# Feed-forward in tiles of 128 tokens, h turned on TensorE, ternary weights made in attention's last step

## The diff under test

The feed-forward goes tile by tile, 128 tokens each, in 37 slots written out instead of a loop over chunks. The up product now has a tile of x as the stationary operand and 512 columns of the weights as the moving one, so h comes out with tokens on partitions; TensorE turns each tile of h (8 transposes of 128 x 128), and the split reads the turned h from PSUM. In a slot TensorE turns the h of the tile before, makes the up product of this tile, perhaps a half projection and a turning of x or of attention's output, and the down product of four tiles earlier. VectorE takes the sum of squares along the free axis, which removes GpSimd and the product by ones from the phase. The attention output is turned straight from g.att, without the DMA to a staging tile. The weights, out_w and the bias are loaded to g.v once the last V of attention is staged; VectorE makes them ternary and adds the bias to x in attention's last step, with one product by ones among TensorE's scores there.

```diff
+WEIGHTS_SCALED = 12
...
+            if r == WEIGHTS_SCALED and i == PAIRS:
+                ring.append(("alpha", 0))
...
+                sp.wait_ge(v_in, HEADS + START)
+                for dst, src in ((g.up32, g.up_t.rearrange("(k p) n -> p k n", p=P)),
+                                 (g.dn32, g.down_t.rearrange("(k p) n -> p k n", p=P)),
+                                 (g.ow32, g.out_w.rearrange("(k p) n -> p k n", p=P)),
+                                 (g.ob, g.out_b.rearrange("(o n) -> o n", o=1).broadcast_to([P, D]))):
+                    sp.dma_start(dst, src).then_inc(w_in, 16)
...
+                def weights_absum():
+                    dve.wait_ge(w_in, 64 + START)
+                    for n, w in enumerate((g.up32, g.dn32)):
+                        dve.tensor_reduce(absum[:, n:n + 1], w, AX.XY, ALU.add, apply_absolute_value=True)\
+                           .then_inc(absummed, 1)
+
+                def weights_to_ternary():
+                    dve.wait_ge(al_ps, 1 + START)
+                    dve.tensor_scalar(alpha[:, :], bank(("alpha", 0))[:, 0:2], 1.0 / (D * FF), 0.5, ALU.mult, ALU.mult)\
+                       .then_inc(al_read, 1)
+                    dve.wait_ge(al_read, 1 + START)
+                    dve.tensor_scalar(alpha_neg[:, :], alpha[:, :], -1.0, None, ALU.mult).then_inc(al_read, 1)
+                    dve.wait_ge(al_read, 2 + START)
+                    for n, (w, ternary) in enumerate(((g.up32, g.up), (g.dn32, g.dn))):
+                        below = g.below.rearrange("p (k n) -> p k n", n=w.shape[2])
+                        dve.tensor_scalar(below, w, alpha_neg[:, n:n + 1], None, ALU.is_lt).then_inc(compared, 1)
+                        dve.wait_ge(compared, 2 * n + 1 + START)
+                        dve.scalar_tensor_tensor(out=ternary[:, :, :], in0=w, scalar=alpha[:, n:n + 1], in1=below,
+                                                 op0=ALU.is_gt, op1=ALU.subtract).then_inc(compared, 1)
+                        dve.wait_ge(compared, 2 * n + 2 + START)
+
+                def output_bias():
+                    for c in range(CHUNKS):
+                        xs = g.x[:, c * TPC:(c + 1) * TPC, :]
+                        dve.tensor_tensor(xs, xs, g.ob.rearrange("p (o n) -> p o n", o=1).broadcast_to([P, TPC, D]),
+                                          ALU.add).then_inc(biased, 1)
...
+                        if i == PAIRS and r == 4:
+                            weights_absum()
+                            weights_to_ternary()
+                            output_bias()
...
+                        if r == WEIGHTS_SCALED and i == PAIRS:
+                            pe.wait_ge(absummed, 3 + START)
+                            bank_is_free(("alpha", 0))
+                            pe.matmul(bank(("alpha", 0))[:, 0:2], all_ones[:, :], absum[:, :], start=True, stop=True)\
+                              .then_inc(al_ps, 1)
...
+LAG = 4
+SLOTS = TILES + LAG + 1
+
+
+def ring_of_sums():
+
+    ring = [("project", a, half) for a in range(2) for half in range(2)]
+    for s in range(SLOTS):
+        if s % TPC >= 2 and s // TPC + 2 < CHUNKS:
+            ring.append(("project", s // TPC + 2, s % TPC - 2))
+        if 0 <= s - LAG < TILES:
+            ring.append(("down", s - LAG))
+    return ring
...
-        att_st = sb("att_st", [P, TPC, D])
-        ones = sb("ffn_ones", [P, P])
...
-                with sp.Fori(1, CHUNKS) as a:
-                    stage(a)
...
-                with pool.Fori(0, CHUNKS - 2) as b:
-                    squares(b)
-                    add_bias(b + 2)
...
+        OF_H, OF_SPLIT = 3, 4
...
+                def turn_attention(a):
+                    pe.wait_ge(at_lo, min(a, 1) + START)
+                    if a >= 2:
+                        pe.wait_ge(xt_lo, a - 1 + START)
+                    for k in range(KD):
+                        for j in range(TPC):
+                            last = pe.transpose(ps_t[:, k, j * P:(j + 1) * P], g.att[:, a * TPC + j, k * P:(k + 1) * P],
+                                                ident)
+                    last.then_inc(at_ps, 1)
...
+                def up_product(t):
+                    b, cols = t // TPC, slice(t % TPC * P, (t % TPC + 1) * P)
+                    if t % TPC == 0:
+                        pe.wait_ge(xt_lo, b + 1 + START)
+                    for half in range(2):
+                        if t:
+                            pe.wait_ge(h_ready, 2 * (t - 1) + half + 1 + START)
+                        w = slice(half * CT, (half + 1) * CT)
+                        for k in range(KD):
+                            pe.matmul(ps_u[:, half, :], th[:, b % 2, k, cols], up[:, k, w], start=k == 0, stop=False)
+                            last = pe.matmul(ps_u[:, half, :], tl[:, b % 2, k, cols], up[:, k, w], start=False,
+                                             stop=k == KD - 1)
+                        last.then_inc(u_ps, 1)
+
+                def turn_h(t):
+                    for half in range(2):
+                        pe.wait_ge(h_ready, 2 * t + half + 1 + START)
+                        if t:
+                            pe.wait_ge(h_lo, 2 * (t - 1) + half + 1 + START)
+                        for m in range(4):
+                            c = half * CT + m * P
+                            last = pe.transpose(ps_h[:, half, m * P:(m + 1) * P], hf[:, t % OF_H, c:c + P], ident)
+                        last.then_inc(ht_ps, 1)
+
+                def down_product(t):
+                    bank_is_free(("down", t))
+                    y = bank(("down", t))[:, 0, :]
                     for m in range(KF):
...
+                        if m % 4 == 0:
+                            pe.wait_ge(h_lo, 2 * t + m // 4 + 1 + START)
+                        pe.matmul(y, hh[:, t % OF_SPLIT, m, :], dn[:, m, :], start=m == 0, stop=False)
+                        last = pe.matmul(y, hl[:, t % OF_SPLIT, m, :], dn[:, m, :], start=False,
+                                         stop=m == KF - 1)
+                    last.then_inc(dn_ps, 1)
...
+                for s in range(SLOTS):
+                    b, j = s // TPC, s % TPC
+                    if tile(s - 1):
+                        turn_h(s - 1)
+                    if tile(s):
+                        up_product(s)
+                    if j >= 2 and there(b + 2):
+                        project(b + 2, j - 2)
+                    if j == 0 and there(b + 2):
+                        turn_attention(b + 2)
+                    if j == 2 and there(b + 1):
+                        turn_normal(b + 1)
+                    if tile(s - LAG):
+                        down_product(s - LAG)
...
+                def h_deviation(b):
+                    act.wait_ge(h_sq, TPC * (b + 1) + START)
+                    act.wait_ge(hrr_ready, b + START)
+                    act.activation(hrms[:, :], ssq[:, b % 2, :], ACT.Sqrt, scale=1.0 / FF).then_inc(hrms_ready, 1)
+
+                def gelu(t, half):
+                    act.wait_ge(u_ps, 2 * t + half + 1 + START)
+                    if t >= OF_H and half == 0:
+                        act.wait_ge(ht_ps, 2 * (t - OF_H + 1) + START)
+                        act.wait_ge(h_sq, t - OF_H + 1 + START)
+                    act.activation(hf[:, t % OF_H, half * CT:(half + 1) * CT], ps_u[:, half, :], ACT.Gelu)\
+                       .then_inc(h_ready, 1)
+
+                def high(t, half):
+                    act.wait_ge(ht_ps, 2 * t + half + 1 + START)
+                    if t >= OF_SPLIT and half == 0:
+                        act.wait_ge(dn_ps, t - OF_SPLIT + 1 + START)
+                    act.activation(hh[:, t % OF_SPLIT, 4 * half:4 * half + 4, :],
+                                   ps_h[:, half, :].rearrange("p (m t) -> p m t", t=P), ACT.Copy).then_inc(h_hi, 1)
...
+                for s in range(SLOTS):
+                    b, j = s // TPC, s % TPC
+                    for half in range(2):
+                        if tile(s - 1):
+                            high(s - 1, half)
+                    for half in range(2):
+                        if tile(s):
+                            gelu(s, half)
+                    if j == 0:
+                        if there(b + 2):
+                            attention_high(b + 2)
+                        if there(b - 1):
+                            h_deviation(b - 1)
+                        if there(b + 1):
+                            deviation(b + 1)
+                    if j == 2 and there(b + 1):
+                        normal_high(b + 1)
...
+                def low(t, half):
+                    dve.wait_ge(h_hi, 2 * t + half + 1 + START)
+                    dve.tensor_tensor(hl[:, t % OF_SPLIT, 4 * half:4 * half + 4, :],
+                                      ps_h[:, half, :].rearrange("p (m t) -> p m t", t=P),
+                                      hh[:, t % OF_SPLIT, 4 * half:4 * half + 4, :].bitcast(F32), ALU.subtract)\
```

(209 more changed lines are left out.)

301 lines of the change are left out of this document (27 added, 274 removed).

## The program it belongs to

```python
def _ternary_linear(x, w):
    alpha = jnp.mean(jnp.abs(w))
    w_t = jnp.sign(w) * (jnp.abs(w) > 0.5 * alpha).astype(w.dtype)
    ...
    rms = jnp.sqrt(jnp.sum(x * x, axis=-1, keepdims=True)) / jnp.sqrt(jnp.asarray(d, x.dtype))
    x_norm = x / (rms + EPS)
    return jnp.einsum('bsd,fd->bsf', x_norm, w_q)
h = jax.nn.gelu(_ternary_linear(x, w_up), approximate=False)   # 256 -> 1024
return _ternary_linear(h, w_down)                              # 1024 -> 256
...
x = x + attention(layernorm(x))          # its last product and bias, out_w and out_b, are done in phase_ffn
x = x + ffn(layernorm(x))
```

## The kernel as it stood

| What | us |
|---|---|
| median of 3 runs | 2635.19 |
| lowest and highest run | 2620.78 and 2635.2 |
| profiled execution, its own time | 2621.94 |
| profiled execution, its span | 2620.2 |
| PE busy in the span | 2295.3 (88%) |
| DVE busy | 1829.6 (70%) |
| ACT busy | 1452.3 (55%) |
| POOL busy | 725.4 (28%) |
| granted TensorE clock, mean of the span | 0.922 |

### Profiler output for the unedited kernel

How to read it: one execution, slowest core, us unless ns; L and a number is a source line. 1 busy time by engine, 2 the same in 40 slices (tenths; PEclk the granted TensorE clock), 3 DMA queues, 4 the chain that set the end, 5 groups by cost and what they waited for, 6 DMA issues and landing times. The chain is left out here.

```text
span 2620.2 us, 48098 instructions
## 1 busy us (share of the span) xinstructions
PE 2295.3 (88%) x15160; PEld 1660.0 (63%) x15160; DVE 1829.6 (70%) x4161; ACT 1452.3 (55%) x3292; POOL 725.4 (28%) x895
## 2 busy tenths in 40 slices
PE   5789999999999994777538785999999999999997
PEld 5643333333334333766428275888899999999997
DVE  5589989988898934777544745433377787787775
ACT  3418877877787882444311101332267777777775
POOL 0001111111111112777540842774012222222112
PEclk9859999999999996888769885999999999999999
DMA  4552123113112101000020014122357667666764
GB/s 161 185 69 29 26 34 42 26 26 50 26 26 36 16 2 63 16 16 9 7 32 0 0 71 142 33 96 82 77 169 211 196 198 214 204 190 210 210 189 109
DMA packets 156637, 229.07 MB, mean 87 GB/s; under 512 B 25744, under 2 KB 94368, under 8 KB 153312
## 3 DMA queue, kind: packets, MB, share of 16 engines
q1 hardware_dynamic: 135936, 204.62, 28.3%
q0 software_dynamic: 16352, 18.69, 4.0%
q10 hardware_dynamic: 4224, 4.19, 0.5%
HBM read 166.47 MB, written 49.95 MB: 83 GB/s over the span
## 5 line engine op out<-in xcount | busy, mean ns | idle before, releaser
L714 ACT ACTIVATE probs<-ps_s 128x512 f32<-128x512 f32 (+3 forms) x1240 | 578.5, 535 | 164.2 <-PE ps_s L791 157.1
L648 DVE TENSOR_REDUCE maxes<-ps_m 128x1 f32<-128x512 f32 x768 | 481.5, 682 | 0.0
L772 PE MATMUL ps_m<-k_stack,q_stack 48*128 48x512 f32 (+3 forms) x1280 | 449.8, 443 | 22.8 <-DMA k_stack<-q_k_hi 18.6
L791 PE MATMUL ps_s<-q_stack,k_stack 50*128 50x512 f32 (+3 forms) x1240 | 412.0, 422 | 28.1 <-ACT probs L714 19.4
L791 PEld LDWEIGHTS ps_s<-q_stack,k_stack 50*128 50x128 f32 x1240 | 201.1, 188 | 351.4 <-ACT probs L714 328.3
L806 PE MATMUL ps_o<-probs,v_stack 128*32 128x512 f32 (+3 forms) x2560 | 326.9, 550 | 12.8 <-ACT o_sb L722 9.9
L2087 ACT ACTIVATE moe_silu<-ex_ps_g 128x256 f32<-128x256 f32 (+3 forms) x376 | 157.5, 419 | 293.8 <-PE ex_ps_u L145 195.4
L619 POOL TENSOR_SCALAR_AFFINE_SELECT probs<-probs 128x128 f32<-128x128 f32 (+1 forms) x320 | 115.5, 361 | 728.3 <-ACT probs L714 728.3
L644 DVE CUSTOM_DVE_ANT_0 max_out<-ps_m,const 128x512 f32<-128x512 f32 (+3 forms) x512 | 237.8, 487 | 54.4 <-PE ps_m L772 43.3
L143 PE MATMUL ex_ps_y<-moe_dnh,moe_hh 128*128 128x256 f32 (+1 forms) x880 | 271.5, 309 | 0.0
L2034 DVE TENSOR_TENSOR moe_h<-moe_silu,ex_ps_u 128x256 f32<-128x256 f32 (+1 forms) x329 | 153.4, 466 | 159.2 <-ACT moe_silu L2087 157.1
(11 more groups left out here) (240 smaller groups left out, 5023.9 us busy)
## 6 DMA issues: line engine op xcount, KB each, us to landing
moe_up<-in_w_up SPq DMA_DIRECT2D x80, 768.0 KB, 6.5
moe_up<-in_w_up SPq DMA_DIRECT2D x40, 512.0 KB, 6.5
moe_dn<-in_w_down SPq DMA_DIRECT2D x40, 512.0 KB, 3.8
moe_dn<-in_w_down SPq DMA_DIRECT2D x40, 384.0 KB, 3.2
slots_in<-moe_zero SPq DMA_DIRECT2D x39, 256.0 KB, 2.1
moe_rows<-slots_in SPq DMA_DIRECT2D x39, 256.0 KB, 5.7
q_k_hi<-qkh SPq DMA_DIRECT2D x8, 1024.0 KB, 4.2
q_k_lo<-qkl SPq DMA_DIRECT2D x8, 1024.0 KB, 6.4
```

The source lines that it names most:

```text
L648: dve.reduce_max(out, scored, AX.X).then_inc(max_used, 1)
L714: act.activation(probs[:, n % (3 * TPC), q0:], bank_of_score(n)[:, q0:], ACT.Exp, scale=SCALE)\
L772: pe.matmul(bank(("max", i * PT + x))[:, 0:w], q_st[u][at:at + STACK, t * P:(t + 1) * P], k_st[u][at:at + STACK, c * CT:c * CT + w], start ...
L791: pe.matmul(bank_of_score(n)[:, q0:], k_st[u][at:at + SCORED, kt * P:(kt + 1) * P], q_st[u][at:at + SCORED, c * CT + q0:(c + 1) * CT], sta ...
```

## On the chip

The edit saved 3.1% of the run time.

The changed kernel takes 2548.03 us as the median of 4 runs (2539.36 to 2551.89), beside 2628.53 us (2620.78 to 2635.2, 4 runs) for the kernel before: ratio 0.969, 95% interval 0.9645 to 0.9735, some 80 us less. The profiled execution took 2539.36 us with a span of 2537.3 us, where before took 2621.94 and 2620.2. One execution of the kernel of experiment 2 took 3550.04 us at a granted clock of 0.55, where its others had 0.93, and is left out of its time.

What follows compares the result with a forecast made beforehand. TensorE was taken to bound the feed-forward: prologue to 1014, eight chunks at 25.3 to 26 us (about 200, two projections done before), tail 3, ending near 1217 instead of 1280. Forecast 2563 us, range 2538 to 2592.

Steps and rivals of the forecast that it cites:

- the certain part: Feed-forward prologue: 17 us of ternary weights leaving the path, called nearly all certain; the other 45 hang on overlap.
- The work would just fit under attention's last step: VectorE in attention's last step: at most 17 us of weights and 10 us of bias fit a 33.6 us idle stretch.
- the sum: Feed-forward: prologue ends near 1014, eight chunks about 200 us, tail 3, end near 1217 instead of 1280, 63 less.
- The low part of h would fall to about 700 ns because GpSimd leaves: VectorE in the feed-forward: with GpSimd out of the phase, this instruction falls from 1304 ns to about 700.
- TensorE's work in a chunk would be 25.3 us at full clock: Feed-forward: TensorE's present 24.1 us a chunk becomes 27.5 with the transposes, and 25.3 at full clock.
- The 32 transposes: TensorE, each feed-forward chunk: 32 more transposes, eight taking 1.09 us, add 4.4 us, less 1 us for products by ones.
- the present work: TensorE in the old feed-forward: 24.1 us a chunk, from 47.18 busy of 60 us applied to 30.7 us.
- The factor for the clock: TensorE in the feed-forward: granted clock 0.92 before, full clock after, taking a chunk from 27.5 to 25.3 us.
- Perhaps 80 where slots run without gaps: Feed-forward: a gain of perhaps 80 us instead of 63 where the slots run without gaps.
- TensorE's waits would be rare by the slots' offset: Feed-forward: VectorE needs some 19 us a chunk, ScalarE 15, so TensorE bounds, and offset slots make its waits rare.
- The strongest way to slower: Feed-forward slots: in-order handoffs leave TensorE idle as now, 35 us a chunk; with attention delayed, about 2657 us; slower: 0.02.
- Weights that hold attention back: Attention's last step: delayed weights hold attention back by 10 us, part of the slower case of about 2657 us.

Runs made afterwards that it cites:

- experiment 2: Kernel before with GpSimd squaring only the first of eight pieces of h and adding none (output scaled wrongly): 2585.64 us beside 2636.64, ratio 0.9808.

## Afterwards

### Why the prediction was right, and where it was off

The prediction was 2563 us with a range of 2538 to 2592; 2548.03 us lies in it, 15 below the point.

**The main cause of the measured time.** In the feed-forward of before, GpSimd squared h beside VectorE and slowed it, and TensorE, waiting for VectorE in a fixed order, was busy 79% of the time with part of it below full clock. The kernel before, 1034 to 1280 us (count | busy us, mean ns | idle before):

```profile
L1162 PE MATMUL ffn_ps_y<-dn_ternary,ffn_hh 128*128 128x256 f32 x256 | 85.5, 354 | 36.8 <-DVE ffn_hl L981 21.7 <-DVE x L1002 15.1
...
L1030 DVE TENSOR_SCALAR ffn_xn<-x,ffn_mv,ffn_rr 128x256 f32 x24 | 27.9, 1220 | 0.2
```

Before the down products TensorE waited 21.7 us for the low part of h and 15.1 us for VectorE's reading of the projection, whose PSUM banks the down product shares. (The phase had seven PSUM banks in all, not four as the description of the kernel before says; the sharing of two is as described.) The normalised x was slowed as the low part was: 1220 ns, against 408 with GpSimd still.

The change takes GpSimd out and gives TensorE a slot order in which it does not wait, and TensorE is busy 60.00 of 60 us at full clock. Behind the first up product this gains 63.1 us; the weights, made under attention, gain the other 21.5 with the shorter prologue. Four traces split the 63.1 (us from the first up product to the last output). In the loop over chunks "GpSimd works" is the kernel before with its squares, and "GpSimd still" is the loop with the weights moved and seven of eight squares left out (with the weights moved alone it takes 246.4). In the slots "GpSimd still" is the change, and "GpSimd works" is the change with a load on GpSimd that nobody needs, 163.6 us busy in the stage, where the squares and bias of before took 169.4:

| | GpSimd works | GpSimd still |
|---|---|---|
| loop over chunks | 245.0 | 196.3 |
| tiles in slots | 196.3 | 181.9 |

Either step alone gains 48.7, and the second one after it only 14.4: they overlap, since both cure TensorE's waits for VectorE. It is not right to say which of the two "made" the 49 us. The step to slots also holds more than an order: the low part of h reads PSUM there, where GpSimd does not slow it (below), and how the 48.7 divide between that and the order was not measured. With GpSimd out, the turn of h one slot later alone is worth 19.0 us. The loop with GpSimd still leaves out seven of eight squares and all their sums, though, so it is no kernel. With h lying with its tokens on partitions, one VectorE instruction of 1223 ns a tile can take them over.

**The weights were the certain part: right.** It was said that 4 us of loads and 17 us of setup would leave the path. The first up product came 21.0 us sooner after attention's end (23.5 us instead of 44.5). With the weights moved and the loop over chunks kept it came 17.2 us sooner, and the kernel took 2613.04 us beside 2636.64; the other 3.8 us are the transfer of the attention output to a staging tile, which the change also drops.

**The work would just fit under attention's last step: right, but nearer than the sum.** VectorE finished the bias at 988.4 and attention ended at 989.8, half a microsecond sooner than before. The sum had 27 us of work (17 for the weights, 10 for the bias) for an idle stretch of 33.6. It took 33.2 us from start to end: 10.0 of them VectorE waited for TensorE's product that sums the weights, a wait that the sum left out.

**The low part of h would fall to about 700 ns because GpSimd leaves: right in number, only half in cause.** It measured 683 ns. The old form of the instruction, both operands in SBUF, does fall to 751 with GpSimd still; but the new form reads PSUM and took 678 with GpSimd busy 50.47 of 60 us beside it. The turn on TensorE protects it by itself. The Trainium skill says of this, in the page "SBUF — State Buffer", section "Who interferes with whom", that a VectorE instruction with at most one SBUF input, outside its two-port modes, does not contend with GpSimd, and that one with two SBUF inputs does with a GpSimd instruction that reads SBUF. The traces agree: 678 beside 683 for the first kind, 1304 beside 751 for the second, and 1179 and 1220 beside 408 for the normalised x, a tensor_scalar, which the same section names among those that can take the shared ports.

**TensorE's work in a chunk would be 25.3 us at full clock: this is the step that was off.** In the unbroken stretch it measured 23.1, and over the whole stage 181.9 us where the sum had 203 (from 1014 to 1217). That is 21 of the 22 us by which the feed-forward ended earlier than forecast (1195.2, not 1217). Two terms were too large. The 32 transposes were put at 4.4 us a chunk, from a group of eight that lasted 1.09 us with its start and end; in a full stream the next product starts 0.80 us after the first of eight (1102.06 to 1102.86), so 3.2 us. The larger miss is the present work, put at 24.1 us a chunk times 0.92 for the clock, 22.2 us; what the 23.1 leave for it after 3.2 us of transposes, and with some 0.8 us of products by ones put back, is 20.7. The factor for the clock was not the fault: in the loop over chunks with GpSimd still, at a granted clock of 1.00 from 1100 to 1160 us, TensorE was busy 52.78 of 60 us, which is 22.0 us of a chunk of 25.0. So the rest lies in counting busy time where the stream is broken by waits. A likely reason, not measured by itself: a down product is busy 0.28 us but in a stream the next one starts after 0.12, so each stop adds the end of one product to the busy time.

**"Perhaps 80 where slots run without gaps" came true without a term behind it.** The slots did run without gaps and the feed-forward ended 84.6 us sooner, not 63. But the 25.3 us of the sum were already TensorE's work without any wait, so nothing in the sum led to 80. That 2548 lies 15 us below the point comes from the size of that work; the mechanism, TensorE as the bound with hardly a wait, was as said.

**TensorE's waits would be rare by the slots' offset: right, and the offset is needed.** With the turn and split in the slot of their own up product the kernel took 2598.84 us, with four split buffers; of the 60.3 us that the stage grew, 41.3 came from the ring of buffers, one too short for that order, since a fifth gave them back. With it the kernel took 2566.95 us beside 2633.34, and the stage was 19.0 us longer than after the change: TensorE waited 15.4 us for the gelu, instead of 3.0.

**The strongest way to slower did not come.** It held that handoffs in order would leave TensorE as idle as before and a chunk would take 35 us. With the turn and split one slot earlier and four buffers it was near: the stage took 242.2 us, 30.3 a chunk. Weights that hold attention back did not come either.

### What to carry to other kernels

Before you put a cost on an operation on VectorE, see which of its operands lie in SBUF and what GpSimd does at that time: the same instruction cost 751 or 1304 ns here. When work is put in slots, count for each ring of buffers how many tiles are alive between writer and last reader in that very order; one too few cost 41 us here, in a stage of 242. Price an engine's work by the distance of starts in an unbroken stretch (23.1 us a chunk here), not by busy time in a stretch with waits (25.3). And do not add the gains of two cures of one wait.

### What the runs showed of the hardware that was not expected

Attention's end moves between executions though nothing there differs. Of six profiled executions with the same attention, all with the weights moved, two end it at 989.8 and 990.0 us and four at 998.5 to 1005.7. In the execution profiled with only the weights moved, TensorE's granted clock dropped in attention's last step while it was nearly always busy; from 920 to 940 us it had been 1.00 with TensorE busy 18.91 of 20 us, and from 930 to 980 us it never waited longer than 1.0 us. Stretches of that execution and of the kernel before:

```profile
940.00:960.00 20.00, 19.86 (x89) 9.19 (x91) 6.76 (x16) 10.84 (x26) 2.11 (x7) 0.57 0.38 127
960.00:975.00 15.00, 14.48 (x58) 3.87 (x52) 0.44 (x1) 9.27 (x20) 1.17 (x4) 0.54 0.00 0
```

```profile
940.00:960.00 20.00, 18.20 (x129) 8.54 (x129) 2.89 (x16) 15.71 (x37) 3.54 (x10) 1.00 0.01 2
960.00:975.00 15.00, 12.77 (x92) 3.80 (x84) 0.00 (x0) 14.74 (x32) 2.08 (x8) 1.00 0.01 1
```

Near the lower of the two levels (1.2 GHz) TensorE finished 147 products in 35 us instead of 221, and attention ended at 1005.4 instead of 990.3. That is 15 us, as much as lies between the lowest and the highest run of the kernel before (2620.78 and 2635.2); that it is the same thing in those runs was not tested. The other three late ones (998.5, 1002.0 and 1005.7) have a granted clock of 0.61 from 940 to 975, and the two early ones have 1.00. The load of the weights, which falls into 940 to 960, is not enough to cause it: the change's profiled execution has the same share of DMA there, 0.38, and keeps 1.00. Whether it makes the drop more frequent was not tested, as only one execution without that load was read. What makes the clock drop stays open.
